# One perceiver layer on one core: a reordered beginning, four context slots, and the keys of thirteen groups turned by DMA

## The diff under test

The context gets four slots instead of two. The first loads are reordered and the weights of the context come in two halves on two queues. TensorE begins with 34 matmuls whose results are not used. The latents' norm comes after the folding of the weights, their queries after group 1, and only the key half of bw is made at the beginning, the value half after the last group. The tables for later stages are loaded in pieces in steps 2 to 7. The keys of groups 0 to 12 are turned by two DMA transposes each, issued on SyncE's queue, instead of by eight transposes on TensorE and a copy on ScalarE; those of the last four groups stay as they were. The three memsets that clear the rows 66 to 127 of the operands are gone, and the matmuls on keyA read 66 rows instead of 128. The steps are written out instead of looped. Some semaphores share names now, which is left out here.

```diff
+CTX_SLOTS = 4
+WARM = 34
...
-        ctxn = v(take(2 * 2 * DC), "p (s t c) -> p s t c", s=2, t=2)
-        ctxt = v(take(2 * 2 * PAIR, parts=CT), "p (s k n) -> p s k n", s=2, k=2)
+        ctxn = [v(take(2 * DC), "p (t c) -> p t c", t=2) for _ in range(2)]
+        ctxt = [v(take(2 * PAIR, parts=CT), "p (k n) -> p k n", k=2) for _ in range(2)]
...
+        ctxn += [v(take(2 * DC), "p (t c) -> p t c", t=2) for _ in range(2)]
+        ctxt += [v(take(2 * PAIR, parts=CT), "p (k n) -> p k n", k=2) for _ in range(2)]
...
             def reload(g, s):
                 sp.wait_ge(sem("ctx_stats"), g + 1)
                 sp.wait_ge(sem("kv_mm"), g + 1)
-                load_ctx(g + 2, s)
+                load_ctx(g + CTX_SLOTS, s)
+            def turn_keys(g, s):
+                sp.wait_ge(sem("lo_done"), g + 1)
+                for t in range(2):
+                    sp.dma_start_transpose(keyB[:, :, g * PAIR + t * P:g * PAIR + (t + 1) * P],
+                                           v(k16[:, s, t], "p h d -> p (h d)")).then_inc(sem(f"keyB_in{s}"), 16)
             def copy_high(g):
-                sp.wait_ge(sem("keyB_done"), 16 * (g + 1))
+                sp.wait_ge(sem(f"keyB_in{g % 2}"), 32 * (g // 2 + 1))
                 sp.wait_ge(sem("keyA_in"), 16 * (g + 1))
                 sp.dma_start(keyA[0:DH, :, bass.ds(g * PAIR, PAIR)], keyB[0:DH, :, bass.ds(g * PAIR, PAIR)]
                              ).then_inc(sem("keyA_in"), 16)
-            sp.dma_start(wc_raw, v(wkvT, "(k p) n -> p k n", k=2)).then_inc(sem("wc_in"), 16)
-            sp.dma_start(colc, cols_ctx).then_inc(sem("wc_in"), 16)
+            def tables(n):
+                if n < TABLE_CUTS:
+                    at, to = (early + (NROW - early) * i // TABLE_CUTS for i in (n, n + 1))
+                    sp.dma_start(rowv[:, at:to], rows[at:to].partition_broadcast(P)).then_inc(sem("tables_in"), 16)
+                elif n == TABLE_CUTS:
+                    sp.dma_start(cst[:, C_TRI:], consts[:, C_TRI:]).then_inc(sem("tables_in"), 16)
+                elif n == TABLE_CUTS + 1:
+                    sp.dma_start(colv[:], cols).then_inc(sem("tables_in"), 16)
+                    sp.dma_start(gt_sb[:], v(gateT, "(k p) n -> p k n", p=P)).then_inc(sem("tables_in"), 16)
+                    sp.dma_start(lrw_sb[:], lrw).then_inc(sem("tables_in"), 16)
+            early = ROW["bo"][0]
+            sp.dma_start(colc, cols_ctx).then_inc(sem("colc_in"), 16)
+            sp.dma_start(wc_raw[:, 0], wkvT[0:CT]).then_inc(sem("wc_in0"), 16)
             load_ctx(0, 0)
             load_ctx(1, 1)
-            sp.dma_start(wq, v(wqT, "(k p) n -> p k n", k=2)).then_inc(sem("latent_weights_in"), 16)
-            sp.dma_start(wl, v(wlkvT, "(k p) n -> p k n", k=2)).then_inc(sem("latent_weights_in"), 16)
-            for g in range(4):
-                reload(g, g % 2)
-            with sp.Fori(2, NCP // 2 - 1) as it:
-                for s in range(2):
-                    reload(2 * it + s, s)
-                    copy_high(2 * it + s - 4)
-            for g in range(NCP - 6, NPAIR - LATE):
-                copy_high(g)
+            sp.dma_start(wq, v(wqT, "(k p) n -> p k n", k=2)).then_inc(sem("wq_in"), 16)
+            load_ctx(2, 2)
+            load_ctx(3, 3)
+            for g in range(NPAIR - LATE + 3):
+                if 2 <= g < NPAIR - LATE + 2:
+                    turn_keys(g - 2, g % 2)
+                if g >= 3:
+                    copy_high(g - 3)
+                if g < NCP - CTX_SLOTS:
+                    reload(g, g % CTX_SLOTS)
+                if g == 0:
+                    sp.dma_start(keyA[DH:DH + 1], key_ones).then_inc(sem("keyA_in"), 16)
+                    sp.wait_ge(sem("mask16_done"), 1)
+                    for h in range(HEADS):
+                        sp.dma_start(keyA[DH + 1:KR, h, :], mask16).then_inc(sem("mrow_in"), 16)
+                if g == 1:
+                    sp.dma_start(wl, v(wlkvT, "(k p) n -> p k n", k=2)).then_inc(sem("latent_weights_in"), 16)
+                if g >= 2:
+                    tables(g - 2)
             sp.wait_ge(sem("ctx_stats"), NCP)
             sp.wait_ge(sem("kv_mm"), NPAIR)
+            sp.wait_ge(sem("bw_mm"), 2)
...
+            pool.memset(ones16[:], 1.0).then_inc(sem("ones16_set"), 1)
             pool.memset(mhalf[:], -0.5)
             pool.memset(eps_c[:], LN_EPS)
             pool.memset(ones[:], 1.0)
-            pool.memset(ones16[:], 1.0)
...
-            pool.memset(qT_max, 0.0)
-            pool.memset(qT_exp, 0.0)
-            pool.memset(per_head_room[:, :, 0:NKEY // 2], 0.0).then_inc(sem("rows_clear"), 1)
-            pool.wait_ge(sem("lat_done"), H2)
-            pool.wait_ge(sem("tables_in"), 80)
+            pool.wait_ge(sem("rows0_in"), 16)
             pool.tensor_tensor(gqk, row("qn_g"), row("kn_g"), ALU.mult).then_inc(sem("pool_link"), 1)
-            pool.wait_ge(sem("qr_ready"), 1)
-            pool.tensor_tensor(heads8(qn), heads8(qf), per_head(qr), ALU.mult).then_inc(sem("pool_link"), 1)
-            pool.wait_ge(sem("pool_link"), 2)
-            pool.tensor_tensor(heads8(qn), heads8(qn), gqk.unsqueeze(1).to_broadcast([P, 2 * HEADS, DH]), ALU.mult
-                               ).then_inc(sem("qn_ready"), 1)
+            def scale_queries():
+                pool.wait_ge(sem("qr_ready"), 1)
+                pool.tensor_tensor(heads8(qn), heads8(qf), per_head(qr), ALU.mult).then_inc(sem("pool_link"), 1)
+                pool.wait_ge(sem("pool_link"), 2)
+                pool.tensor_tensor(heads8(qn), heads8(qn), gqk.unsqueeze(1).to_broadcast([P, 2 * HEADS, DH]), ALU.mult
+                                   ).then_inc(sem("qn_ready"), 1)
             def low(g, s):
                 pool.wait_ge(sem("hi_done"), g + 1)
...
                 if not isinstance(g, int) or 1 <= g < NPAIR + 1:
                     scale_keys(g - 1, 1 - s)
-            for g in range(7):
+            for g in range(NCP):
                 pool_step(g, g % 2)
-            with pool.Fori(0, 4) as it:
-                for k in range(2):
-                    pool_step(2 * it + 7 + k, (7 + k) % 2)
-            pool_step(NCP - 1, 1)
+                if g == 2:
+                    scale_queries()
...
+            act.dma_start(wc_raw[:, 1], wkvT[CT:2 * CT]).then_inc(sem("wc_in1"), 16)
...
-                if not isinstance(g, int) or g >= 2:
-                    act.wait_ge(sem("key_tr"), g - 1)
+                if g >= NPAIR - LATE + 2:
+                    act.wait_ge(sem("key_tr"), g - 1 - (NPAIR - LATE))
+                elif g >= 2:
+                    act.wait_ge(sem(f"keyB_in{s}"), 16 * (g - s))
...
-                if has(g - 4, NPAIR):
-                    store_keys(g - 4, s)
...
-            evac(bw, bank[6][:, 0:512], "bw_mm", 1, "bw_done")
+            evac(bw[:, 0:C], bank[6][:, 0:C], "bw_mm", 1, "bw_done")
             evac(v(lnT, "p a b -> p (a b)"), bank[5], "lnT_mm", 1, "lnT_done")
-            for g in range(7):
+            for g in range(NCP):
                 act_step(g, g % 2)
-                if g == 0:
+                if g == 1:
...
-                if g == 1:
-                    act.wait_ge(sem("rows_clear"), 1)
-                    act.dma_start(keyA[DH:DH + 1], key_ones).then_inc(sem("keyA_in"), 16)
-                    act.wait_ge(sem("mask16_done"), 1)
-                    for h in range(HEADS):
-                        act.dma_start(keyA[DH + 1:KR, h, :], mask16).then_inc(sem("mrow_in"), 16)
-            with act.Fori(0, 4) as it:
-                for k in range(2):
-                    act_step(2 * it + 7 + k, (7 + k) % 2)
-            act_step(NCP - 1, 1)
             last = NPAIR - 1
             high(last - 2, 0)
             key_norm(last - 1, 1)
-            store_keys(last - 4, 0)
             square(last, 0)
+            evac(bw[:, C:2 * C], bank[1][:, 0:C], "bw_mm", 2, "bw_done")
...
-            dve.wait_ge(sem("wc_in"), 32)
-            for k in range(2):
-                ins = dve.tensor_scalar(wc[:, k], wc_raw[:, k], colc[:, k:k + 1], None, ALU.mult)
-            link(ins, "wg_done")
+            dve.wait_ge(sem("colc_in"), 16)
             for k in range(2):
                 ins = dve.tensor_scalar(bfree[:, k], ones[0:CT], colc[:, 2 + k:3 + k], None, ALU.mult)
             link(ins, "bfree_done")
-            dve.wait_ge(sem("x_in"), 16)
-            dve.wait_ge(sem("rows0_in"), 16)
-            norm(xbuf, lat, R_LAT, "ln_l_g", "ln_l_b", "lat_done", twice=True)
-            dve.wait_ge(sem("cmean_mm"), 1)
             for k in range(2):
-                ins = dve.tensor_tensor(wc[:, k], wc[:, k], bank[7][0:CT, 0:512], ALU.subtract)
-            link(ins, "wprep_done")
+                dve.wait_ge(sem(f"wc_in{k}"), 16)
+                ins = dve.tensor_scalar(wc[:, k], wc_raw[:, k], colc[:, k:k + 1], None, ALU.mult)
+            link(ins, "wg_done")
+            def less_mean():
+                dve.wait_ge(sem("cmean_mm"), 1)
+                for k in range(2):
```

(119 more changed lines are left out.)

22 lines of the change are left out of this document (11 added, 11 removed).

## The computation

```python
# L0_xattn: latents x [256, 256] attend to a context ctx [4096, 192]; 4 heads of 64
xn, ln = layernorm(ctx), layernorm(layernorm(x))
q  = ln @ Wq.T
kv = concatenate([xn @ Wkv.T, ln @ Wlkv.T])        # 4096 + 256 rows
k, v = kv[..., :256], kv[..., 256:]
qn = rmsnorm(q, qn_g) / 8                          # per head of 64
kn = rmsnorm(k, kn_g)
attn = where(mask, qn @ kn.T, -max)
out = softmax(attn) @ v @ Wo.T + bo
x = x + out
x = x + L0_attn(layernorm(x))    # a delta rule with a triangular solve, and a small mlp
x = x + L0_ffn(layernorm(x))     # 8 experts, top 1
```

## The kernel as it stood

| Quantity | Before |
|---|---|
| Time, median of 3 runs | 326.02 us |
| Span of the profiled execution | 321.6 us |
| PE busy | 280.8 us (87%) |
| DVE busy | 186.2 us (58%) |
| ACT busy | 161.3 us (50%) |
| POOL busy | 138.6 us (43%) |
| PE busy in 0 to 10 us | 3.46 us |
| PE busy in 40 to 90 us, in stretches of 10 us | 9.76, 9.59, 10.00, 9.84, 9.86 us |
| DVE, ACT and POOL busy in 60 to 70 us | 7.56, 8.62, 7.36 us |
| DMA share in 0 to 10, in 60 to 70 us | 0.81, 0.44 |
| Chain that ended last | PE 44%, DVE 24%, issue 6%, POOL 6%, ACT 4% |

### One profiled run, no edit

One profiled execution on the slowest core, in us unless ns is written; L12 is line 12 of the kernel. 1 busy time (PEld: TensorE's weight loads), 2 busy tenths in 40 slices (PEclk: granted clock), 3 DMA queues, 4 the chain that ended last, 5 costly groups with the idle time before them and its releaser, 6 DMA issues.

```text
span 321.6 us, 6591 instructions
## 1 busy us (share of the span) xinstructions
PE 280.8 (87%) x2199; PEld 231.9 (72%) x2199; DVE 186.2 (58%) x509; ACT 161.3 (50%) x346; POOL 138.6 (43%) x172
## 2 busy tenths in 40 slices
PE   1988999999964998888979789888688999999995
PEld 0576878787752796777967666765465999999993
DVE  2549577777789799999967454763568000000001
ACT  1154588888887797897989702110113221111220
POOL 1955777877785475666557713500231000000000
PEclk9999799999997799999999979997999999999999
DMA  7923144433329601706217099500000043000000
GB/s 209 330 83 108 51 115 130 116 101 113 82 58 368 246 3 30 249 3 198 83 45 234 2 305 409 219 0 0 0 2 0 2 145 119 0 2 0 2 0 33
DMA packets 27745, 33.72 MB, mean 105 GB/s; under 512 B 2180, under 2 KB 24324, under 8 KB 27588
## 3 DMA queue, kind: packets, MB, share of 16 engines
q1 hardware_dynamic: 26112, 30.68, 29.5%
q10 hardware_dynamic: 1608, 2.71, 2.7%
HBM read 31.38 MB, written 0.26 MB: 98 GB/s over the span
## 4 chain that ended last, share of the span: by engine, by line
PE 44%; DVE 24%; issue 6%; POOL 6%; ACT 4%; DVEq 1%; POOLq 0%; ACTq 0%
PE bank L1180 26%; DVE S L843 4%; PE bank L1315 3%; PE bank L1327 3%; DVE S L948 3%; PE bank L1316 3%; PE bank L1264 2%; POOL S L424 2%; POOL S L419 2%; PE bank L1329 1%; PE bank L1529 1%; DVE small L832 1%; ACT S L631 1%; DVE S L960 1%; POOL R L430 1%
## 5 line engine op out<-in xcount | busy, mean ns | idle before, releaser
L1180 PE MATMUL bank<-S 96*128 96x256 f32 (+4 forms) x376 | 87.6, 387 | 5.1 <-DVE S L997 1.9
L1180 PEld LDWEIGHTS bank<-S 96*128 96x128 f32 (+2 forms) x376 | 68.5, 189 | 20.3 <-ACT S L514 4.5
L631 ACT ACTIVATE S<-bank 128x512 f16<-128x512 f32 (+1 forms) x136 | 68.5, 621 | 10.7 <-PE bank L1316 10.4
L462 POOL TENSOR_TENSOR S<-S 128x256 f16<-128x256 f32 x68 | 51.8, 762 | 29.2 <-ACT S L631 18.5
L843 DVE TENSOR_REDUCE S<-bank 128x2 f32<-128x512 f32 (+1 forms) x68 | 46.2, 683 | 1.5 <-PE bank L1264 1.0
L1147 DVE TENSOR_TENSOR S<-bank,S 128x256 f16<-128x256 f32 x9 | 3.8, 424 | 62.9 <-ACT S L687 37.5
L948 DVE TENSOR_TENSOR S<-S 128x256 f16<-128x256 f32 x68 | 32.1, 475 | 8.5 <-PE bank L1329 4.3
L1315 PE MATMUL bank<-S,R 128*128 128x256 f16 x136 | 34.6, 280 | 1.7 <-ACT S L631 1.1
L1316 PE MATMUL bank<-S,R 128*128 128x256 f16 x136 | 34.2, 278 | 0.0
L1327 PE MATMUL bank<-R,S 128*128 128x129 f16 x272 | 32.5, 221 | 1.2 <-POOL S L462 0.9
L1180 PE MATMUL bank<-R,S 128*128 128x256 f32 x144 | 32.6, 380 | 0.0
(11 more groups left out here) (187 smaller groups left out, 443.9 us busy)
## 6 DMA issues: line engine op xcount, KB each, us to landing
R<-in_wo_dram SPq DMA_DIRECT2D x9, 1024.0 KB, 8.3
R<-in_wi_dram SPq DMA_DIRECT2D x5, 1024.0 KB, 13.4
wi_res<-in_wi_dram SPq DMA_DIRECT2D x4, 1024.0 KB, 8.7
S<-in_ctx_dram SPq DMA_DIRECT2D x16, 192.0 KB, 2.8
S<-in_ctxT_dram SPq DMA_DIRECT2D x16, 192.0 KB, 2.8
R<-R SPq DMA_DIRECT2D x13, 128.0 KB
rowv<-in_rows_dram ACTq DMA_DIRECT2D x1, 1280.5 KB, 9.8
S<-in_gates_dram SPq DMA_DIRECT2D x1, 768.0 KB, 4.5
```

The costliest lines, as they stand in the source:

```text
L462: pool.tensor_tensor(p_lo[:, s, 0:T], prob[:, s, 0:T], p_hi[:, s, 0:T], ALU.subtract).then_inc(sem("plo0_done"), 1)
L631: ins = act.activation(dst[:, s], bank[s % 2], ACT.Exp, scale=1.0 / (RANGE * RANGE))
L1180: ins = pe.matmul(dst, lhsT[k], rhs[k], start=k == 0, stop=k == n - 1)
```

## On the chip

Change in run time: +4.6%.

The changed kernel takes 339.63 us (median of 4 runs, 338.79 to 340.66) against 325.3 us before (median of 4 runs beside it). The ratio is 1.0459, with a 95% interval of 1.0406 to 1.0511: slower by 4.6%. The profiled execution spans 337.9 us, 16.3 us more than before. The kernel before was run again beside each set of experiments: the medians of its fast runs are 324.0 to 325.6 us, its single runs 322.0 to 329.0 us, and the changed kernel was timed in the first set only; so a difference of 1 or 2 us between two medians is not told from chance by the times alone, and the profiled executions have to show where it comes from.

The account below looks back on a forecast made before the run. TensorE and a four-engine chain were taken to bind the key and value stage together. 326.0 - 4.8 (chain) - 6 (beginning) + 1.4 (bw's tail, DMA queue) = 316.6 us, range 308 to 328 us.

Parts of the forecast that it names:

- The chain allows about 4.05 us a group: Key and value stage: without ScalarE's copy, the four-engine chain falls from 4.43 us a group, gaining 4.8 us.
- Group 2's keys near 24 to 25 us, 6 us gained: Beginning: group 2's keys, before at 30.54 us, come sooner, including about 4 us from the first group's earlier start.
- The queries' new place, put at nothing: Beginning: waiting for latent queries was named only as delaying groups 1 and 2 before; the sum has no cost for it.
- The later stages stay: Stages after the key and value stage: no change in time.
- Slow transposes as the strongest way to a slower kernel, near 360 us: Key stage: non-overlapping 2.8 us DMA transposes make 7.5 us a group, losing 40 us; slower by over 1%: 0.15.
- The tail, half of bw deferred (0.4 us): Tail: making the deferred half of bw there costs about 0.4 us.

## Afterwards

### Why the prediction was wrong

The forecast was 316.6 us, faster by 9 us; the measured time is 339.63 us, 14.3 us slower than the 325.3 us of before. Of the 23 us between forecast and measurement some 9 us are gains that did not come (the 4.8 us of a shorter chain and 4.5 us of the 6 us of the beginning); the rest are costs that the sum put at nothing.

The main cause is the new place of the latent queries' work in the engines' orders, together with the half clock at which TensorE works after such a stall. In the changed kernel TensorE waits 6.75 us after group 4's products for VectorE to split the queries and 4.59 us before group 6's for VectorE to copy the turned ones, and makes group 6's products in 6.87 us instead of 3.62 us, at a granted clock of 0.50 between 53 and 56 us. Group 6's raw keys (its keys as VectorE takes them from the product) come at 60.09 us against 48.61 us, 11.5 us of the 16.3 us by which the profiled spans differ. With that copy moved one step earlier and nothing else, the kernel took 334.31 us, 5.3 us less, and with all query work put back 334.57 us. With all of it put back one stall stayed, of 4.36 us before group 6: TensorE, which turns no keys now, got there before the copy.

So this is the largest part of those undone alone, and not the whole. Undone alone in the changed kernel, the new beginning gave back 2.2 us, the DMA transposes 1.4 us and the 66 rows 0.8 us; the last two lie within the scatter of the runs, and the traces show where they act. Undone one on top of the other, the queries brought the start of the attention forward by 5.5 us, the turning of the keys by 2.7 us, the beginning by 5.6 us and the rows by 0.1 us; the rows then took 3.3 us off the profiled span. With the queries back in place the beginning thus costs as much as they did. Undone alone it gave less; there group 0's raw keys came 2.3 us sooner instead of 3.4 us, and why is not shown. The four undone alone sum to 9.5 us of the 14.3 us, so they overlap. With all four undone the kernel took 321.89 us, about the time of the one before (0.987, 0.975 to 0.998), so four slots, the tables in pieces and the steps written out cost nothing that the times show.

Point by point:

- **"The chain allows about 4.05 us a group" (4.8 us gained): wrong.** The prediction took ScalarE's copy of the turned keys off a chain of waits that had named it, and so came from 4.43 us a group to 4.05 us. A second chain of the same length doesn't hold that copy: GpSimd scales the keys of one group and so frees a slot; VectorE fills it with raw keys, takes the next context's statistics and the sums of squares of the group before, waits for ScalarE's roots, and hands GpSimd the next scale. The changed kernel's timeline of one turn of it (start us, us, engine, line; between 69 and 74 us, where TensorE has no stall):

```profile
69.03 0.88 DVE L832 SCALAR_TENSOR_TENSOR S<-bank,small,S 128x256 f32<-128x256 f32 x2 [0.69 <-POOL S L455]
69.82 0.61 DVE L811 BATCH_NORM_STATS2 small<-S 128x6 f32<-128x192 f32 x2
...
70.47 0.69 DVE L852 TENSOR_REDUCE small<-S 128x8 f32<-128x512 f32 x1
...
71.07 0.24 DVE L816 BATCH_NORM_AGGREGATE small<-small 128x2 f32<-128x6 f32 x2
...
71.34 0.30 ACT L563 ACTIVATE small<-small,eps_c 128x2 f32<-128x2 f32 x1 [0.77 <-DVE small L816]
71.55 0.19 ACT L586 ACTIVATE small<-small 128x8 f32<-128x8 f32 x1
...
71.77 0.17 DVE L856 TENSOR_SCALAR small<-small 128x8 f32<-128x8 f32 x1 [0.46 <-ACT small L586]
71.98 0.20 DVE L858 RECIPROCAL small<-small 128x8 f32<-128x8 f32 x1
...
72.26 1.04 POOL L455 TENSOR_TENSOR S<-S,small 128x512 f32<-128x512 f32 x1 [1.10 <-DVE small L858]
...
73.50 0.88 DVE L832 SCALAR_TENSOR_TENSOR S<-bank,small,S 128x256 f32<-128x256 f32 x2 [0.69 <-POOL S L455]
```

  One turn is 73.50 - 69.03 = 4.47 us, against 4.43 us before. With the keys turned on TensorE again and nothing else put back, groups 6 to 15 come every (100.30 - 60.04) / 9 = 4.47 us too: where the keys are turned doesn't matter to this chain. TensorE, which the change did relieve, made its products every 3.67 us between 60 and 71 us and then waited.
- **"Group 2's keys near 24 to 25 us, 6 us gained": wrong.** They came at 29.00 us, 1.5 us sooner than before, and the first group's products started at 12.96 us against 13.29 us, not 4 us sooner. The matmuls ahead did what was said of them (first product 1.96 us against 3.73 us; with the queries put back it took 3.73 us again), but the weights' folding was now behind the statistics of group 0, for whose context VectorE waited until 10.84 us; TensorE idled for 4.63 us, and group 0 ran at half clock. With the old beginning, on top of the old queries and key turns, group 0's keys came at 15.82 us instead of 19.22 us. The Trainium skill says the same of idle time, "TensorE: Matmul & The Clock Gate", section "HAM oscillation — how this bites in real kernels": waits for data let the clock fall back, so that the next piece of work starts slow. This trace agrees, with 6.47 us for 3.62 us of products.
- **The queries' new place, put at nothing: wrong.** The sum let the lead of the beginning last to the end. At group 3 the changed kernel led by 1.5 us, at group 6 it was 11.5 us behind. The sum left out that TensorE, in its fixed order, may not start group 5 before the split queries are there, nor group 6 before their copy. The moved lines were in the diff; their partners on the other engines were not followed.
- **"The later stages stay": wrong by some 3 us.** The matmuls that read 66 rows take the same time as those with 128 at either clock (0.42 and 0.27 us), but the full clock came later. In the kernel before, with only those rows changed, the time rose from 325.55 us to 328.97 us (1.0112, 1.0038 to 1.0187).
- **Slow transposes as the strongest way to a slower kernel, near 360 us: the wrong one.** Their price was far smaller. The queue needs 2.53 us to issue two, they land after 2.6 us (median; the longest 7.0 us), and they overlap. ScalarE waited once for one:

```profile
76.22 0.72 ACT L575 ACTIVATE S<-S 128x256 f16<-128x256 f32 x2 [3.07 <-DMA R<-S]
```

  Group 10 came 6.40 us after group 9 there, 1.9 us more than the 4.47 us of the others, and with the turning put back on TensorE group 15 came 2.0 us sooner. With the query copy a step earlier ScalarE waited for them four times, 5.2 us in all: the price shows more where less else stalls.
- **The tail, half of bw deferred (0.4 us): right within half a us.** From group 15's raw keys to the attention it is 17.1 us in both kernels.

### What to carry to other kernels

Where several engines run in fixed orders, follow each moved line to its partners: work placed a step later on one engine stalls every engine whose next step waits for it, and a stage that is a closed chain, as this one with its 4.47 us a group, gives nothing of that back. Before crediting a shortened chain, look for a second chain of the same length through the same steps, and read the period of each engine's own rows. Here early work for TensorE did not pay, as a pause of 4.63 us followed it; and the matmuls over fewer rows had the same duration and still cost clock.

### What the runs showed of the hardware that was not expected

- **Rows and the granted clock.** In the eight profiled executions with 66 rows the attention began at half clock for 7.20 to 9.80 us; in the three with 128 rows for 3.14, 3.58 and 3.95 us. Three pairs of kernels differ in the rows (and the clearing of them) alone: the kernel before, the changed one, and the one with queries, turning and beginning put back. In the last pair the work up to there was the same within 0.16 us and TensorE was busy without a gap in both. "TensorE: Matmul & The Clock Gate" of the Trainium skill, section "Why this matters for your kernels", says that a single matmul over few rows takes as long as one over 128. The durations here agree at each clock; what the rows do to the clock is shown by these runs. Why they do it was not tried.
- **DMA transposes cost the DMA engines more a byte.** All queues of the 16 engines were busy for 32.2% of 321.6 us = 103.6 us with 33.39 MB before, 37.8% of 337.9 us = 127.7 us with 36.80 MB after. The added 3.41 MB are the 26 transposes of 128 KB; 24.1 us for them are 7.1 us a MB, against 3.1 us a MB for the traffic before. The changed kernel with only the turning put back on TensorE gives nearly the same: 31.0% of 337.0 us = 104.5 us with 33.39 MB, so 23.2 us or 6.8 us a MB. The Trainium skill, "Advanced Engine Details and Errata", section "X-Bar Transpose (TRN2)", calls them as fast as regular DMAs. Their time to land is near that of a regular load (2.6 us for 128 KB, beside 2.9 us for a context load of 192 KB); their time on the engines is over twice as long a byte. The packets of the changed kernel:

```profile
DMA packets 42338, 37.15 MB, mean 110 GB/s; under 512 B 16388, under 2 KB 38532, under 8 KB 42308
```

  Before, 2180 packets were under 512 B; with only the turning put back on TensorE, 2245.
